# Fp32r scores for eleven of sixteen units, a new order on the engines, and a re-ordered second layer, in a fused attention and FFN kernel

### What is the reference?

```python
# layer 0: paged attention with 32 query heads on 8 key heads, then a ternary matrix
q, k, v = x @ Wq.T, x @ Wk.T, x @ Wv.T                  # q, k: RMS norm, then rotary positions
k_all = concat([k_cache[block_table], k]); v_all = concat([v_cache[block_table], v])   # 512 + 32 keys
scores = where(valid, einsum('bqhd,bkhd->bhqk', q, k_all) * SCALE, -1e30)
o = einsum('bhqk,bkhd->bqhd', softmax(scores), v_all)
x = x + (o @ Wo.T) @ w_ffn
# layer 1: linear + LoRA of the two best of eight experts, then a quantised gated FFN
base = x @ W.T; gates = softmax_of_top2(x @ Wr.T + bias)
y = base + 2 * einsum('bter,bte,eor->bto', x @ A, gates, B)
qg, qu = quantise(bf16(y) * inv_gate), quantise(bf16(y) * inv_up)
inter = bf16(clip(silu(qg @ w_gate * ...) * (qu @ w_up * ...)))
x = x + quantise(inter * inv_inter) @ w_down * ...
```

### Which lines change?

Attention: of every 16 units, 11 instead of 8 are split (all but units 0, 6, 7, 8 and 9). The high and low keys have two buffers each, the low queries are made by GpSimd for up to four units at a time, and VectorE masks ahead of the reciprocal. ScalarE gets another order. The splitting of the second layer's weights is done in every second unit of the first tile (before: every fourth), from raw weights that were loaded in the first phase. The table of rows for the cached values, which GpSimd's indirect transfers read, is made in the first phase; the wait for the last stores moves from the end of the first phase to the second load of keys. In the second layer the product with the ternary matrix takes two fp32r parts, the quantisation of gate and up is done in separate stages, and all the lists of stages are re-ordered; the first rows of x, its constants and the first folded tiles are prepared in the attention phase.

```diff
-            for g in range(BANKS):
-                sp.wait_ge(stored[g], stores_before(STEPS + g))
+            in_steps([(load_raw, 0), (load_x, -3), (load_weights, 0), (load_wo, -2), (keep_mask, 0), (store, 5), (load_first_pages, 0), (load_first_rows, 9)])
+            sp.wait_ge(raw_loaded, RAW_LOADS * 16)
...
+                three = ((x_hi, lo), (x_lo, hi), (x_hi, hi))
+                order = [(i, k) for i in range(3) for k in range(KT)] if u else [(i, k) for k in range(KT) for i in range(3)]
+                for i, k in order:
+                    if u == 0 and i == 0:
+
+                        pe.wait_ge(w_lo_made, k + 1)
...
+        SPLITS, KEYS_AHEAD, QUERIES_AHEAD = 2, 3, 4
+        WHOLE = (0, 6, 7, 8, 9)
...
-        k_hi = sb("k_hi", [P, KEYS], F32R)
-        k_lo = sb("k_lo", [P, KEYS], F32R)
-        q_hi = sb("q_hi", [P, P], F32R)
-        q_lo = sb("q_lo", [P, P], F32R)
+        k_hi = sb("k_hi", [P, SPLITS, KEYS], F32R)
+        k_lo = sb("k_lo", [P, SPLITS, KEYS], F32R)
+        q_hi = sb("q_hi", [P, 2, OG, P], F32R)
+        q_lo = sb("q_lo", [P, 2, OG, P], F32R)
...
-            after = tile * UNITS + unit - FIRST_PART - behind
-            return after // PART_EVERY if after >= 0 and after % PART_EVERY == 0 and after // PART_EVERY < len(parts) else None
+            i, odd = divmod(unit - HK - behind, 2)
+            return i if not odd and 0 <= i < len(parts) else None
...
         def is_split(unit):
 
-            return unit % 2 == 1
+            return unit % PAIR in split_units
...
-            pipeline(pool, TILES, UNITS, [(split_queries, HK - 2), (load_values, HK // 2)])
+            def low_queries(tile, unit):
+                if unit % OG:
+                    return
+                par, h, slot = unit // HK % 2, unit % HK, unit // OG % 2
+                first, last = group_heads(unit)
+                pool.wait_ge(q_hi_made, group_count(tile, unit) + 1)
+                nc.gpsimd.tensor_tensor(q_lo[:, slot, first:last, :], q_seq[par][:, h + first:h + last, :],
+                                        q_hi[:, slot, first:last, :].bitcast(F32), ALU.subtract).then_inc(q_lo_made, 1)
+
+            pipeline(pool, TILES, UNITS, [(low_queries, HK - QUERIES_AHEAD), (load_values, HK // 2)])
...
                 dve.wait_ge(scores_done, n + 1)
+                nc.vector.memset(tick[:, :], 0.0)
...
-            pipeline(dve, TILES, UNITS, [(await_scores, HK), (invert, HK + 1), (mask_and_max, HK), (normalise, HK + 1), (low_keys, HK - 2), (scale_weights, 0), (low_weights, 0)], peeled=2)
+            pipeline(dve, TILES, UNITS, [(await_scores, HK), (mask_and_max, HK), (invert, HK + 1), (low_keys, HK - 2), (normalise, HK + 1), (scale_weights, 0), (low_weights, 0), (make_constants, 0), (keep_last_outs, HK + 4)])
...
-            pipeline(act, TILES, UNITS, [(keep_folded, HK + 8), (high_keys, HK - 2), (keep_turned, HK + 3), (exponentials, HK), (high_weights, 0), (await_parts, 0)] + [(keep_outs(bank), HK + 4 + bank) for bank in range(OG)],
-                     peeled=2)
+            pipeline(act, TILES, UNITS, [(keep_folded, HK + 8), (first_folded, HK), (keep_turned, HK + 3)] + [(keep_outs(bank), HK + 4 + bank) for bank in range(OG)]
+                     + [(exponentials, HK), (high_keys, HK - KEYS_AHEAD), (high_queries, HK - QUERIES_AHEAD), (high_weights, 0)])
...
-                nc.tensor.matmul(outer[:, :], folded[:, b, :], ffn[:, :], start=True, stop=True).then_inc(ffn_done, 1)
+                nc.tensor.matmul(outer[:, :], keep["folded_lo"][:, b, :], ffn[:, :], start=True, stop=False)
+                nc.tensor.matmul(outer[:, :], keep["folded_hi"][:, b, :], ffn[:, :], start=False, stop=True).then_inc(ffn_done, 1)
...
-            in_order([(add_ffn, 0), (wide_high, 1), (down, 4), (wide_low, 1), (turn_quant, 2), (turn_x, 0), (gate_or_up(0), 2),
-                      (turn_hidden, 1), (gate_or_up(1), 2), (lora_out, 1), (turn_inter, 3)])
+            in_order([(wide_high, 1), (add_ffn, 0), (wide_low, 1), (turn_quant(0), 2), (down, 4), (turn_x, 0), (turn_hidden, 1),
+                      (turn_quant(1), 2), (lora_out, 1), (gate_or_up(0), 2), (gate_or_up(1), 2), (turn_inter, 3)])
...
-            in_order([(round_x, 2), (weigh_best, 1), (keep_quant, 2), (split_x, 0), (keep_hidden, 1), (gate_sigmoid, 2), (to_bf16, 1), (keep_inter, 3)])
+            in_order([(high_folded, 0), (keep_inter, 4), (round_x(0), 2), (weigh_best, 1), (round_x(1), 2), (keep_quant(0), 2), (keep_hidden, 1), (split_x, 0),
+                      (keep_quant(1), 2), (to_bf16, 1), (gate_sigmoid, 2)])
...
             in_order([
-                (smooth_for_gate, 2), (smooth_for_up, 2), (make_silu, 3), (peak_x, 2), (scale_x, 2), (times_up, 3), (rate_x, 2), (bias_logits, 1), (await_logits, 1),
-                (clip_inter, 3), (take_best, 1), (await_best, 1), (make_x1, 0), (find_best, 1), (clip_quant, 2), (cast_best, 1), (smooth_inter, 3),
-                (pick, 1), (peak_inter, 3), (add_picks, 1), (step_inter, 3), (gate_hidden, 1), (rate_inter, 3), (round_inter, 3),
-                (quantise_inter, 3), (split_x, 0), (add_down, 4)])
+                (smooth_for_gate, 2), (smooth_for_up, 2), (peak_x(0), 2), (make_silu, 3), (scale_x(0), 2), (peak_x(1), 2), (rate_x(0), 2), (times_up, 3),
+                (bias_logits, 1), (await_logits, 1), (scale_x(1), 2), (take_best, 1), (make_x1, 0), (await_best, 1), (rate_x(1), 2), (find_best, 1),
+                (clip_quant(0), 2), (cast_best, 1), (clip_inter, 3), (pick, 1), (clip_quant(1), 2), (add_picks, 1), (smooth_inter, 3), (gate_hidden, 1),
+                (peak_inter, 3), (add_down, 4), (step_inter, 3), (rate_inter, 3), (round_inter, 3), (split_x, 0), (quantise_inter, 3)])
```

More of the change, by code:

```diff
@@ L303, in project @@
                 hi, lo = w_of[p % 2][:, 0], w_of[p % 2][:, 1]
-                if t == 0:
+                if t == 0 and p:
                     pe.wait_ge(w_lo_made, (p + 1) * KT)
@@ L312, in project @@
                     pe.wait_ge(crossed_made, u - ROPED + 1 - BANKS)
[L313 to L316, removed]
+                three = ((x_hi, lo), (x_lo, hi), (x_hi, hi))
[3 more added lines that the diff above has]
+                        pe.wait_ge(w_lo_made, k + 1)
+                    ins = nc.tensor.matmul(proj[u % BANKS][:, :], three[i][0][:, t, k, :], three[i][1][:, k, :],
+                                           start=((i, k) == order[0]), stop=((i, k) == order[-1]))
                 ins.then_inc(proj_done, 1)
@@ L579, in _ @@
                 pool.wait_ge(rows_counted, b + 1)
+            for g in range(BPT):
+                pool.iota(slot_i[g * PSIZE:(g + 1) * PSIZE, :], [[0, 1]], base=0, channel_multiplier=1).then_inc(slots_counted, 1)
+                pool.wait_ge(slots_counted, g + 1)
             pool.wait_ge(ident_zero, 1)
@@ L691, in attention_phase @@
         v_new_loaded = [sem(f"a_v_new_loaded{i}") for i in range(BPT)]
+        q_loaded = [sem(f"a_q_loaded{i}") for i in range(2)]
         k_hi_made = sem("a_k_hi_made")
@@ L708, in attention_phase @@
         folded_kept = sem("a_folded_kept")
-        w_loaded = [sem(f"a_w_loaded{i}") for i in range(2)]
+        f_hi_made = sem("a_f_hi_made")
+        experts_counted = sem("a_experts_counted")
+        lang_loaded = sem("a_lang_loaded")
+        constant_step = sem("a_constant_step")
+        x_loaded = sem("a_x_loaded")
         scales_loaded = sem("a_scales_loaded")
@@ L756, in first_sequence, with split_slot, splits_ago, group_heads @@
             return isinstance(tile, int) and tile * UNITS + unit == 0
+        split_units = [unit for unit in range(PAIR) if unit not in WHOLE]
         def is_split(unit):
-            return unit % 2 == 1
+            return unit % PAIR in split_units
         def split_count(tile, unit):
-            return tile * (UNITS // 2) + unit // 2
+            return tile * (UNITS // PAIR) * len(split_units) + unit // PAIR * len(split_units) + split_units.index(unit % PAIR)
+        def split_slot(unit):
+            return split_count(0, unit) % SPLITS
+        def splits_ago(unit, k):
+            at = split_count(0, unit) - k
+            return at // len(split_units) * PAIR + split_units[at % len(split_units)]
+        def group_heads(unit):
+            ours = [u for u in range(unit, unit + OG) if is_split(u)]
+            return ours[0] % OG, ours[-1] % OG + 1
         def group_count(tile, unit):
@@ L771, in seq_of, with last_visit, heads_of @@
             return tile * BPT + unit // HK
+        def last_visit(tile, unit):
+            return isinstance(tile, int) and tile == TILES and unit == -1
+        def heads_of(bank, b, half):
+            dst = heads[:, :, :, b * SEQ:(b + 1) * SEQ].rearrange("p (n i) j t -> p n i j t", i=OG)[:, :, bank]
+            return dst, outs[:, bank, half * 2 * P:(half + 1) * 2 * P].rearrange("p (n j t) -> p n j t", n=HK // OG, j=REP)
         def pair_count(tile, unit):
@@ L788, in load_keys @@
```

(83 more changed lines are left out.)

451 lines of the change are left out of this document (247 added, 204 removed).

### What did one profiled run look like?

One profiled execution on the slowest core, in us unless ns is written; L12 is line 12 of the kernel. 1 busy time (PEld: TensorE's weight loads), 2 busy tenths in 40 slices (PEclk: granted clock), 3 DMA queues, 4 the chain that ended last, 5 costly groups with the idle time before them and its releaser, 6 DMA issues. The chain is left out here.

```text
span 2104.0 us, 50124 instructions
## 1 busy us (share of the span) xinstructions
PE 2031.8 (97%) x14864; PEld 1813.3 (86%) x14864; DVE 1507.5 (72%) x4195; ACT 1524.7 (72%) x3858; POOL 817.9 (39%) x1084
## 2 busy tenths in 40 slices
PE   7999999999989999999999999999999999998897
PEld 5888888888868899999999999999999999986775
DVE  2578777777757777777776777776776776765876
ACT  4378888888877787787787787787787787773443
POOL 0066776766753333343333333343333333320000
PEclk9999999999999999999999999999999999999998
DMA  6744443333468878888888888888888888840111
GB/s 177 191 139 123 126 114 102 104 106 104 110 182 292 304 251 268 285 259 264 284 266 257 279 268 258 285 270 253 283 269 262 270 277 261 262 141 26 51 51 36
DMA packets 344660, 426.62 MB, mean 203 GB/s; under 512 B 32049, under 2 KB 279729, under 8 KB 344562
## 3 DMA queue, kind: packets, MB, share of 16 engines
q1 hardware_dynamic: 307312, 293.08, 46.5%
q0 software_dynamic: 36288, 132.14, 18.3%
q10 hardware_dynamic: 962, 0.25, 0.1%
HBM read 370.68 MB, written 54.67 MB: 202 GB/s over the span
## 5 line engine op out<-in xcount | busy, mean ns | idle before, releaser
L1064 PE MATMUL outs<-probs_t,v_seq 128*128 128x128 f32 x4096 | 548.8, 277 | 0.4 <-ACT heads L1003 0.4
L1064 PEld LDWEIGHTS outs<-probs_t,v_seq 128*128 128x128 f32 x4096 | 497.3, 192 | 10.9 <-ACT heads L1003 5.9
L863 POOL TENSOR_TENSOR q_lo<-q_seq,q_hi 128x128 fp32r<-128x128 f32 x256 | 167.9, 656 | 687.8 <-ACT q_hi L956 686.5
L963 ACT ACTIVATE probs_t<-cached_t 128x512 f32<-128x512 f32 x512 | 302.0, 590 | 159.6 <-PE cached_t L1045 159.2
L944 ACT ACTIVATE probs<-scored,top 128x544 f32<-128x544 f32 x512 | 382.4, 747 | 8.2 <-DVE top L888 7.9
L888 DVE CUSTOM_DVE_ANT_0 scored<-scores,mask_rows 128x544 f32<-128x544 f32 x512 | 361.3, 706 | 0.0
L1045 PE MATMUL cached_t<-ident,probs 128*128 128x128 f32 x2048 | 308.3, 273 | 1.1 <-ACT probs_t L963 1.1
L855 POOL DMA_INDIRECT v_seq<-in_v_cache,rows_now x252 | 258.0, 1024 | 81.7 <-issue 81.7
L1035 PE MATMUL scores<-k_seq,q_seq 128*128 128x288 f32 (+1 forms) x1024 | 282.8, 399 | 4.9 <-PEq L105 4.0
L894 DVE RECIPROCAL inverse<-total 128x1 f32<-128x1 f32 x512 | 83.7, 163 | 275.8 <-PE scores L1031 202.7
L1045 PEld LDWEIGHTS cached_t<-ident,probs 128*128 128x128 f32 x2048 | 246.0, 141 | 30.0 <-issue 4.2
(11 more groups left out here) (173 smaller groups left out, 3503.4 us busy)
## 6 DMA issues: line engine op xcount, KB each, us to landing
k_seq<-in_k_turned SPq DMA_DIRECT2D x1024, 128.0 KB, 2.6
q_kept<-staged SPq DMA_DIRECT2D x128, 256.0 KB, 2.3
q_seq<-q_kept SPq DMA_DIRECT2D x64, 512.0 KB, 5.7
mask_rows<-mask_rows_kept SPq DMA_DIRECT2D x64, 272.0 KB, 4.3
v_seq<-in_w_turned SPq DMA_DIRECT2D x48, 256.0 KB, 3.6
v_kept<-staged SPq DMA_DIRECT2D x128, 64.0 KB, 2.4
v_seq<-in_wo_turned SPq DMA_DIRECT2D x16, 512.0 KB, 4.0
k_kept<-staged SPq DMA_DIRECT2D x32, 256.0 KB, 2.3
```

The lines of the kernel that those rows point to most:

```text
L963: nc.scalar.activation(probs_t[:, unit % 2, 0:CH, :], cached_t[:, :, :], ACT.Copy).then_inc(cached_kept, 1)
L1064: ins = nc.tensor.matmul(outs[:, i, quad * P:(quad + 1) * P], v_seq[par][:, c, h * D:(h + 1) * D], probs_t[:, unit % 2, c, :], start=(c == ...
```

### How long did it take before?

| what | value |
|---|---|
| median of the runs | 2109.02 us |
| the profiled execution's own time, and its span | 2105.82 us, 2104.0 us |
| busy over the span: TensorE, VectorE, ScalarE, GpSimd | 97%, 72%, 72%, 39% |
| first phase, about 0 to 622 us: TensorE's wait for the first weights | 10.8 us, once |
| TensorE's wait ahead of the first score at 625.99 us (behind the end of the phase) | 3.97 us |
| TensorE's wait ahead of the second unit's scores at 630.45 us (for the masking of the first) | 2.31 us |
| 600 to 640 us: TensorE busy, granted clock | 28.66 us of 40, 0.79 |
| attention, 1000 to 1500 us: TensorE, VectorE, ScalarE busy, clock | 497.25, 367.37, 386.91 us of 500, 1.00 |
| the same stretch: share of DMA | 0.84 |
| second layer, 1920 to 2000 us: TensorE, VectorE, ScalarE busy, clock | 71.53, 62.16, 37.27 us of 80, 0.98 |
| last copy of the attention ends, first x1 of the second layer begins | 1897.36 us, 1901.59 us |

### What was expected?

TensorE was taken to bound the attention, busy 497.25 of 500 us. The terms 8 - 5 + 6 + 4 + 2 + 14 = 29 us off 2109 gave 2080 us, range 2050 to 2105 us.

### Faster or slower?

Change in run time: -2.3%.

The kernel after the change takes 2060.45 us (median of four runs, 2059.99 to 2062.57), against 2109.8 us for the kernel before in the same comparison: a ratio of 0.9766 with a 95% interval of 0.9754 to 0.9778, so 2.3% faster. The profiled execution's span goes from 2104.0 to 2058.7 us.

The account below looks back on a forecast made before the run.

Parts of the forecast that it names:

- The step that failed: Second layer: a tile goes from 11.26 to 10.4 us, so 16 tiles give 14 us.
- a shorter chain to the clipped quantities: Second layer: separate gate and up stages shorten the chain behind 1.02 us of waiting in a tile of 11.26 us.
- a cheaper ternary product: Second layer: the ternary product in fp32r saves about 0.3 us a tile.
- the more split units: Attention: ninety-six more split units remove 9 to 16 us; VectorE falling behind eats part, so 8 us counted.
- The way to the other side: Attention: VectorE sets the pace in split runs, losing about 64 us against 45 us of gains: 2128 us; slower: 0.08.
- The charge of 5 us for the weights: Attention: splitting second-layer weights at twice the pace, about 12 us of VectorE in 20 units, costs 5 us.
- The ends of the phases: Phase ends lie on the path: 6 us ahead of the attention, 4 at the second layer, 2 at the start.
- The attention's head: Ahead of the attention: TensorE waits 3.97 and 2.31 us; without stores and page table in the way, 6 us back.
- The start of the second layer: At the second layer 4.2 us pass before the first x1: 4 us back.
- The start of the kernel: At the kernel's start, taking the first product by k gives 2 us.

### Why was the prediction right in direction and too small in size?

I forecast 2080 us with a range of 2050 to 2105 us; the kernel takes 2060.45 us. The sign and the range held. The gain was 49 us by the runs and 45.3 us by the two profiles, against 29 forecast, and the difference sits mostly in one term.

**The step that failed: a tile of the second layer was put at 10.4 us, 14 us gained in all. It takes 9.57 us, and that phase gained 28.0 us.** This is the main cause of the measured outcome. From the first turning of x to the last, TensorE needs 141.4 us where it needed 163.9 us, 22.6 us less; from there to the end 32.3 instead of 37.7 us, 5.4 us less, which the forecast left out. For the tile I had two terms, a shorter chain to the clipped quantities and a cheaper ternary product, and none for the new sequence of the stages. The two terms were sized about right: with the old sequence and an fp32 product a tile takes 10.67 us, and less the 0.37 us of the product that gives 10.30 us, an estimate, since no kernel had it. The missing 0.73 us a tile is what the new sequence brings.

Behind that term at nothing stands a wrong floor. I called TensorE near its limit at 10.4 us, with one wait of 1.02 us in a tile of 11.26 us. But the ends of matmuls are modelled, and short pauses do not show as waits. Further rows of the tile before the change:

```profile
1996.15 0.75 PE L1271 MATMUL wide<-wide_hi,x_hi 128*128 128x324 f32 x4
...
1998.86 0.60 PE L1264 MATMUL x_turned<-ident,x 128*128 128x128 f32 x4
1999.51 0.72 PE L1316 MATMUL gate_up<-gate_up_lo,quant_t 128*128 128x256 f32 x4
...
2002.45 0.38 PE L1326 MATMUL gate_turned<-ident,i_quant 128*128 128x128 f32 x2
```

Start to start, the last four wide matmuls ahead of the turning of the gate half should have taken 0.6 us and took 1.78 us (1996.15 to 1997.93), so that pause was 1.2 us. The turning of x was followed after 0.65 us by the next matmuls (1998.86 to 1999.51), and by 0.44 us in the new sequence (1959.35 to 1959.79). TensorE's work is 9.57 us a tile, as it is now busy for 80.00 us of 80.

**What the new sequence of the stages does.** Three parts make up the 28.0 us, within 0.1 us. With the old sequence and an fp32 ternary product the kernel took 2075.81 us, and from the first turning of x to the end it needed 189.0 us, 12.7 us less than the 201.7 us before the change; that is what the separate gate and up stages and the other preparations of the second layer bring. With the new sequence and the same fp32 product it took 2064.75 us: 11.1 us for the sequence alone. The fp32r product adds 4.3 us. The new list puts both products of gate and up (2.05 us) between the LoRA product and the turning of the next gate half, and takes the down product (0.93 us) out. So TensorE has 6.30 us of work there (1961.26 to 1967.56), while VectorE and ScalarE prepare the quantities; before the change it took 6.74 us (2002.45 to 2009.19) with a pause of 1.2 us in it. There is also a trap in the combination: with the old sequence put back and all else kept, the kernel took 2110.91 us, as long as before the change, because the two parts of the ternary product then come too late. TensorE waits 2.20 us for them in most tiles and runs at half clock behind nearly all of these waits.

**The shorter chain: seen in the old sequence, not needed in the new one.** I counted on separate gate and up stages. In the old sequence the wait went from 1.02 to 0.42 us and a tile from 11.27 to 10.67 us; the other preparations of the second layer were in that kernel too, and no run parts them. In the new sequence they do nothing: with gate and up one right behind the other again the kernel took 2059.02 us, and both halves were clipped by 1966.10 us, just ahead of their turning at 1966.12 us.

**The ternary product in fp32r: right with the new sequence.** I said about 0.3 us a tile; put back to fp32 alone, it cost 0.37 us a tile and 4.3 us in all.

**The attention: 3 us forecast, about 10 us found.** I took 8 us for the more split units and charged 5 us for splitting the second layer's weights at twice the pace. Fifteen tiles gained 7.2 us, and the rest of the first one, behind its first turned probabilities, 2.5 us. With eight of sixteen units split the kernel took 9.8 us more, so the three extra ones are worth 0.10 us each of the 0.09 to 0.17 us that I read off. The new buffers and sequences take some of it back: with eight units split, a tile was 0.24 us longer than before the change. That VectorE eats part of the gain is confirmed: with the low keys made for nine of seventeen pages, less work for VectorE alone, the kernel took 2039.8 us, 20.7 us less. But my picture of it was wrong. I had the subtraction of the low keys at 0.98 us. Between 1000 and 1500 us of the profile before, 77 of the 103 subtractions overlapped GpSimd's making of the low queries and took 0.96 us on average, the 26 others 0.71 us. After the change 104 of 143 run free of it at 0.70 us, but GpSimd's instruction covers up to four units and is longer. VectorE's, GpSimd's and TensorE's timelines after the change show one collision:

```profile
1232.88 0.70 DVE L1011 TENSOR_TENSOR k_lo<-k_seq,k_hi 128x544 fp32r<-128x544 f32 x1
...
1235.13 1.80 DVE L1011 TENSOR_TENSOR k_lo<-k_seq,k_hi 128x544 fp32r<-128x544 f32 x1
...
1237.40 0.72 DVE L992 CUSTOM_DVE_ANT_0 scored<-scores,mask_rows 128x544 f32<-128x544 f32 x1
```

```profile
1235.06 1.29 POOL L954 TENSOR_TENSOR q_lo<-q_seq,q_hi 128x512 fp32r<-128x512 f32 x1 [3.33 <-ACT q_hi L1079]
```

```profile
1238.37 0.38 PE L1158 MATMUL scores<-k_lo,q_hi 128*128 128x288 f32 x1 [0.48 <-DVE top L992]
```

GpSimd starts at 1235.06 us; the same subtraction that took 0.70 us takes 1.80 us, the next masking comes at 1237.40 us, and TensorE waits 0.48 us for it. The Trainium skill says of this, in the page "SBUF — State Buffer", section "SBUF: two separate sides", that VectorE and GpSimd share a pair of ports; whichever starts first, a GpSimd instruction or one of VectorE with two inputs in SBUF, holds the pair for its whole instruction while the other is blocked. The trace agrees: 1.22 us of GpSimd's instruction were left when VectorE's began, and it took 1.10 us longer. The 20.7 us do not come from fewer collisions: in the kernel with nine pages 39 of 144 subtractions still overlap GpSimd's, up to 1.53 us instead of 0.44 us. What the collisions cost in all was not measured, as no kernel was run without them.

**The way to the other side: real, but small.** I had VectorE losing 1 us and more in each run of split units, 64 us in all against 45 us of gains, a kernel of 2128 us. With four runs in a tile, the 1.27 us a tile that less work for VectorE gave back are about 0.3 us a run, an estimate from the two kernels. The 45 us were not worked out: the terms of the sum at their highest, without the charge, come to 42 us.

**The charge of 5 us for the weights: not seen.** The rest of the first tile, in which they are split, gained 2.5 us, more than the 0.5 us of a later tile. No run changes the splitting alone.

**The ends of the phases: right in kind, 12 us forecast, about 8 us found.** The attention's head was put at 6 us. The first scores gained 1.9 us and the rest of the fill 1.8 us more (the first turned probabilities lead by 4.4 us). The granted clock stayed at 0.79 from 600 to 640 us, and TensorE still pauses there, 0.83 us ahead of the scores at 629.17 and at 631.73 us. The start of the second layer gave 3.2 us of 4. The start of the kernel gave what was forecast: the first product began 1.5 us earlier (9.31 us instead of 10.84), and the first turning of the phase led by 1.85 us (112.76 us instead of 114.61). The rest of the first phase gave 1.1 us back, little by little, so that 0.72 us was left at its end; what slows it no run shows.

### What carries over to other kernels?

Where several engines follow fixed lists of stages, the place of a stage in the list can be worth more than its cost: put the matmuls that need nothing new into the stretch in which the other engines prepare the next input. Here that gave 11.1 us. Read the idle time of TensorE from start to start against the same matmuls elsewhere, not from the waits alone; here 1.02 us of named wait stood for about 1.3 us, the 1.69 us that a tile gained less the 0.37 us of the cheaper product. And when a product is cut into parts made by other engines, look at when those parts are made in the list: the same two parts gained 4.3 us in one sequence and cost 35.1 us in the other.

### What did the hardware show that I had not expected?

Short pauses of TensorE were enough to bring its clock to the lower level, 1.2 instead of 2.4 GHz. In the kernel with the old sequence and the fp32r product TensorE waited 2.20 us (2.6 us from start to start) in a tile of 13.6 us. Behind it the wide matmuls ran 1.08 us apart in fours instead of 0.60 us, for about 3.2 us, and the granted clock from 1960 to 1964 us was 0.57. It was not certain: of twelve such waits of 2.20 us, one, at 1920.61 us, left the clock up, and that tile took 12.10 us, about 1.5 us less. Before the change the clock fell once in the steady part of the second layer, behind a wait of 2.01 us at 1929.01 us; behind the waits of 1.02 us it stayed at 1.00 (1950 to 2000 us).

VectorE's subtraction of 128x544 elements took 0.70 us alone and up to 1.80 us when an instruction of GpSimd had started just ahead of it.
